# Two mixture-of-experts layers around an attention: fewer places per expert, down products turned round in the first layer

**Trace summary.** The page is one execution under the profiler, slowest core; times in us unless marked ns, Lnnn a source line. Parts: engine busy times, 40 slices in busy tenths (PEclk is TensorE's granted clock), DMA queues, the critical chain, the costliest instruction groups (busy, mean ns, idle before and its releaser), DMA issues.

```text
span 601.8 us, 10508 instructions
## 1 busy us (share of the span) xinstructions
PE 502.0 (83%) x3520; PEld 408.8 (68%) x3533; DVE 412.5 (69%) x1225; ACT 281.1 (47%) x663; POOL 203.0 (34%) x229
## 2 busy tenths in 40 slices
PE   0729999999999999339899989899987259799992
PEld 0729999999999999238545555455455259798882
DVE  3757788887887775175998767678235647777651
ACT  2413544445444452132336656466753036576771
POOL 6041053250522303457110541402110034757745
PEclk9999999999999999859998999899998559899997
DMA  8663365573645602224340310500002325656754
GB/s 314 193 188 133 106 160 143 164 203 125 158 134 169 192 8 27 31 74 104 80 126 4 61 48 2 109 3 2 2 0 71 107 67 137 153 130 169 170 122 47
DMA packets 48445, 63.73 MB, mean 106 GB/s; under 512 B 6832, under 2 KB 36080, under 8 KB 48368
## 3 DMA queue, kind: packets, MB, share of 16 engines
q1 hardware_dynamic: 37184, 47.02, 25.1%
q0 software_dynamic: 11200, 15.94, 14.7%
HBM read 45.84 MB, written 11.60 MB: 95 GB/s over the span
## 4 chain that ended last, share of the span: by engine, by line
PE 64%; DVE 16%; DMA 7%; ACT 4%; issue 4%; SPq 2%; POOL 2%; POOLq 0%; ACTq 0%; DVEq 0%
PE banks L696 23%; PE banks L745 10%; PE banks L981 6%; PE banks L960 5%; PE banks L1000 5%; PE banks L749 5%; PE banks L729 2%; SPq L398 2%; DVE w_lo L1303 2%; DMA got<-rows,from_row 2%; PE banks L702 2%; DVE banks L1555 2%; DVE hot L1295 2%; ACT gated_y L1112 2%; PE banks L1028 1%
## 5 line engine op out<-in xcount | busy, mean ns | idle before, releaser
L1303 DVE TENSOR_TENSOR w_lo<-stage,w_hi 128x512 fp32r<-128x512 f32 (+1 forms) x200 | 90.7, 504 | 20.3 <-ACT w_hi L1056 19.6
L696 PE MATMUL banks<-xg_hi,w_hi 128*128 128x320 f32 (+2 forms) x328 | 82.3, 333 | 4.4 <-DVE xg_lo L1433 2.2
L631 POOL DMA_INDIRECT res<-gated_y,to_row x24 | 37.9, 1579 | 138.0 <-ACT gated_y L1112 114.5
L1056 ACT ACTIVATE w_hi<-stage 128x512 fp32r<-128x512 f32 (+1 forms) x200 | 83.6, 485 | 0.6 <-DMA stage<-in_w 0.6
L586 POOL DMA_INDIRECT got<-rows,from_row x50 | 52.3, 1046 | 89.9 <-DMA rows<-rows 56.4
L745 PE MATMUL banks<-w_hi,a_hi 128*128 128x256 f32 (+1 forms) x296 | 78.6, 295 | 3.0 <-DVE a_hi L1403 1.8
L1178 ACT ACTIVATE probs<-banks 128x512 f32<-128x512 f32 (+3 forms) x128 | 57.9, 506 | 43.1 <-PE banks L981 42.2
L696 PE MATMUL banks<-xg_lo,w_hi 128*128 128x320 f32 (+2 forms) x328 | 77.7, 319 | 0.0
L696 PE MATMUL banks<-xg_hi,w_lo 128*128 128x320 f32 (+2 forms) x328 | 77.7, 318 | 0.0
L960 PE MATMUL banks<-k_st,q_st 128*128 128x512 f32 (+2 forms) x192 | 68.5, 400 | 7.0 <-DMA q_st<-qk_lo 3.7
L745 PE MATMUL banks<-w_lo,a_hi 128*128 128x256 f32 (+1 forms) x296 | 74.1, 280 | 0.0
(11 more groups left out here) (194 smaller groups left out, 820.5 us busy)
## 6 DMA issues: line engine op xcount, KB each, us to landing
stage<-in_w SPq DMA_DIRECT2D x48, 512.0 KB, 5.7
stage<-in_ffn_w SPq DMA_DIRECT2D x36, 256.0 KB, 3.8
rows<-rows SPq DMA_DIRECT2D x2, 1056.0 KB, 5.4
q_st<-qk_hi SPq DMA_DIRECT2D x12, 128.0 KB
k_st<-qk_hi POOLq DMA_DIRECT2D x18, 64.0 KB, 3.8
xT<-in_xT SPq DMA_DIRECT2D x2, 512.0 KB, 4.1
tok<-res SPq DMA_DIRECT2D x2, 512.0 KB, 4.4
out<-tok SPq DMA_DIRECT2D x1, 1024.0 KB, 4.4
```

Of the source, the lines that this page charges most:

```text
L631: pool.indirect_dma_start(res_d, bass.IndirectOffsetOnAxis(to_row[:, par, t:t + 1], 0), gated_y[:, par, t, :], None, compute_op=ALU.add).t ...
L696: last = pe.matmul(out, w, x, start=start and i == 0, stop=stop and i == len(terms) - 1)
L1056: ins = act.activation(dst, src, ACT.Copy)
L1303: ins = dve.tensor_tensor(lo, src, f32(hi), ALU.subtract)
```

**Starting point.**

| | before |
|---|---|
| time, median of 3 | 601.49 us (599.21 to 602.1) |
| profiled execution: time, span | 603.44 us, 601.8 us |
| TensorE matmul busy | 502.0 us (83%) |
| TensorE weight load busy | 408.8 us (68%) |
| VectorE busy | 412.5 us (69%) |
| ScalarE busy | 281.1 us (47%) |
| GpSimd busy | 203.0 us (34%) |
| mean granted TensorE clock | 0.94 |
| chain that ended last | PE 64%, DVE 16%, DMA 7%, ACT 4% |

**Task.**

```python
# first layer: E, H, F = 8, 256, 1024
h = jnp.einsum('zsbh,ehf->ezsbf', x, w1)
g = jnp.einsum('zsbh,ehf->ezsbf', x, w3)
y = jnp.einsum('ezsbf,efh->ezsbh', jax.nn.silu(h) * g, w2)
out = jnp.einsum('ezsbh,zsbe->zsbh', y, ew)          # ew: two non-zero gates per token
# second layer: 8 experts, 256 -> 512 -> 256
for e in range(NUM_EXPERTS):
    h = jax.nn.gelu(xf @ w1r[:, e, :], approximate=False)
    out = out + gate[:, e:e + 1] * (h @ w2r[e])
```

**Modification.** The first layer gets 288 places instead of 320. Its down products change roles: before, the activations were the stationary operand and the 256 weight columns moved (one set of three matmuls for each of three tiles); now the weights are stationary and 288 places move (one set for each of two halves of the 256 channels). The sums then lie channel by place. ScalarE copies them to SBUF in the first slice of the next pass, TensorE turns them back with six transposes before the down products of the second slice, and ScalarE scales them by the gates after that slice's silu. The second layer gets 352 places instead of 384, and its ninth pass 128 instead of 256. The third tile of a pass gathers, finds and scatters only its real rows (32 in the first layer, 96 in the second) instead of 128. Some semaphores are merged and three fills at the start go away.

```diff
-    L0 = Moe("l0", w1_d.shape[2], True, 5 * P // 2)
-    L1 = Moe("l1", v1_d.shape[1] // E, False, 3 * P, 2 * P)
+    L0 = Moe("l0", w1_d.shape[2], True, 9 * P // 4)
+    L1 = Moe("l1", v1_d.shape[1] // E, False, 11 * P // 4, P)
...
+    y_sum = at("y_sum", [P, KC, L0.nb], F32, PROBS + KC * 3 * C * 4)
...
+    def y_turned(t):
+
+        return bank[6][:, t * C:(t + 1) * C] if t < 2 else bank[7][:, C:2 * C]
...
-            for t, _ in m.tiles_of(e):
-                pool.indirect_dma_start(got[:, par, t, :], None, rows_d,
-                                        bass.IndirectOffsetOnAxis(from_row[:, par, t:t + 1], 0)
+            for t, n in m.tiles_of(e):
+                pool.indirect_dma_start(got[0:n, par, t, :], None, rows_d,
+                                        bass.IndirectOffsetOnAxis(from_row[0:n, par, t:t + 1], 0)
                                         ).then_inc(s[f"gathered{par}"], 16)
...
-                for t, _ in m.tiles_of(e):
-                    pool.indirect_dma_start(res_d, bass.IndirectOffsetOnAxis(to_row[:, par, t:t + 1], 0),
-                                            gated_y[:, par, t, :], None, compute_op=ALU.add
+                for t, n in m.tiles_of(e):
+                    pool.indirect_dma_start(res_d, bass.IndirectOffsetOnAxis(to_row[0:n, par, t:t + 1], 0),
+                                            gated_y[0:n, par, t, :], None, compute_op=ALU.add
                                             ).then_inc(s["added"], 16)
...
+        def down_sums(m, n, f, par, wait_lo):
+
+            cols = m.ups * P
+            for k in range(KC):
+                c = slice(cols + k * P, cols + (k + 1) * P)
+                for i, w in enumerate((w_lo, w_hi)):
+                    pe.matmul(bank[4 + k][:, 0:n], w[:, f, c], a_hi[:, par, 0:n], start=f == 0 and i == 0, stop=False)
+            wait_lo()
+            for k in range(KC):
+                mm = pe.matmul(bank[4 + k][:, 0:n], w_hi[:, f, cols + k * P:cols + (k + 1) * P], a_lo[:, par, 0:n],
+                               start=False, stop=f == m.nf - 1)
+            return mm
...
-                if f == 0:
+                if f == 0 and m.gated:
+                    pe.wait_ge(s["y_out"], KC * e)
+                elif f == 0:
                     pe.wait_ge(s["gy_ready"], e + 1)
...
+                if m.gated:
+                    mm = down_sums(m, m.nb, f, f % 2, lo_ready)
+                else:
+                    mm = down_products(m, m.tiles_of(e), f, f % 2, lo_ready)
+                mm.then_inc(s["a_free"], 1)
+
+            def turn_sums(e, located):
+
+                pe.wait_ge(s["y_out"], KC * (e + 1))
+                pe.wait_ge(s["gy_ready"], e + 1)
+                pe.wait_ge(s["from_ready"], located)
+                for t, n in m.tiles:
+                    for k in range(KC):
+                        mm = pe.transpose(y_turned(t)[0:n, k * P:(k + 1) * P],
+                                          y_sum[:, k, t * P:t * P + n], ident[:, :])
+                mm.then_inc(s["y_turned"], 1)
...
+                    if m.gated and e and f == 1:
+                        turn_sums(e - 1, located)
                     down(e, f)
...
+            if m.gated:
+                turn_sums(m.passes - 1, m.passes)
             pe.wait_ge(s["gy_ready"], m.passes + 1)
...
+            def sums_out(e):
+
+                act.wait_ge(s["a_free"], (e + 2) * m.nf)
+                if e:
+                    act.wait_ge(s["y_turned"], e)
+                for k in range(KC):
+                    act.activation(y_sum[:, k, :], bank[4 + k][:, 0:m.nb], ACT.Copy).then_inc(s["y_out"], 1)
+
             def gated_outputs(e, par):
 
-                act.wait_ge(s["a_free"], (e + 2) * m.nf)
+                if m.gated:
+                    act.wait_ge(s["y_turned"], e + 1)
+                else:
+                    act.wait_ge(s["a_free"], (e + 2) * m.nf)
                 act.wait_ge(s["gy_free"], e + 1)
                 act.wait_ge(s["gates"], e + 1)
                 for t, rows_n in m.tiles_of(e):
-                    ins = act.activation(gated_y[0:rows_n, par, t, :], bank[4 + t][0:rows_n, 0:C], ACT.Copy,
+                    y = y_turned(t) if m.gated else bank[4 + t][:, 0:C]
+                    ins = act.activation(gated_y[0:rows_n, par, t, :], y[0:rows_n, :], ACT.Copy,
                                          scale=gate_of[0:rows_n, par, t:t + 1])
...
                     stage(e, f)
+                    if f == 1 and m.gated and not first:
+                        gated_outputs(e - 1, 1 - par)
                     if f == 0:
-                        if not first:
+                        if not first and m.gated:
+                            sums_out(e - 1)
+                        elif not first:
                             gated_outputs(e - 1, 1 - par)
                         split_hi(m, e, m.nf - 2)
                         split_hi(m, e, m.nf - 1)
...
+            if m.gated:
+                sums_out(m.passes - 1)
             gated_outputs(m.passes - 1, (m.passes - 1) % 2)
```

More of the change, by code:

```diff
@@ L291, in build @@
         sem("group_ready"), sem("spare_ready"), sem("consts_ready"))
-    gn_stats, gn_mean, gn_var, gn_std = sem("gn_stats"), sem("gn_mean"), sem("gn_var"), sem("gn_std")
+    gn_stats, gn_mean, gn_scale = sem("gn_stats"), sem("gn_mean"), sem("gn_scale")
     normed, xnT_ready, turned, rows_copied = sem("normed"), sem("xnT_ready"), sem("turned"), sem("rows_copied")
@@ L306, in build @@
             "up_done", "up_free", "a_hi_done", "a_ready", "a_free", "gy_ready",
-            "added", "all_added", "gy_free") + (("sil_done",) if m.gated else ())}
+            "added", "all_added", "gy_free") + (("sil_done", "y_out", "y_turned") if m.gated else ())}
         moe_sems[m.name].update({"o_" + n: sem(f"{m.name}_o_{n}") for n in (
@@ L313, in build @@
             + (("sil_done", "left") if m.gated else ())})
-    wqkv_hi_done, wqkv_lo_done = sem("wqkv_hi_done"), sem("wqkv_lo_done")
+    wqkv_parts = sem("wqkv_parts")
     proj_mm, proj_hi, proj_free = sem("proj_mm"), sem("proj_hi"), sem("proj_free")
@@ L550, in _ @@
         pool.memset(gated_o[:, :, :], 0.0).then_inc(spare_ready, 1)
-        pool.memset(hot[:, :, L0.nb:NB], 0.0)
-        pool.memset(hot_o[:, :, L0.nb:NB], 0.0)
-        link(pool.memset(gated_y[:, :, NT - 1, :], 0.0))
         link(pool.memset(ident[:, :], 0.0))
@@ L596, in further @@
             pool.sem_inc(dma_go, 1)
-            for t in range(NT):
-                pool.indirect_dma_start(got_o[:, t, :], None, rows_d,
-                                        bass.IndirectOffsetOnAxis(from_row_o[:, t:t + 1], 0)
+            for t, n in m.tiles:
+                pool.indirect_dma_start(got_o[0:n, t, :], None, rows_d,
+                                        bass.IndirectOffsetOnAxis(from_row_o[0:n, t:t + 1], 0)
                                         ).then_inc(s["o_gathered"], 16)
@@ L603, in further @@
             pool.sem_inc(dma_go, 1)
-            for t in range(NT):
-                pool.indirect_dma_start(res_d, bass.IndirectOffsetOnAxis(to_row_o[:, t:t + 1], 0),
-                                        gated_o[:, t, :], None, compute_op=ALU.add
+            for t, n in m.tiles:
+                pool.indirect_dma_start(res_d, bass.IndirectOffsetOnAxis(to_row_o[0:n, t:t + 1], 0),
+                                        gated_o[0:n, t, :], None, compute_op=ALU.add
                                         ).then_inc(s["o_added"], 16)
@@ L716, in rank, with find @@
             mm.then_inc(ranked, 1)
-        def find(out, one_hot, tiles=NT):
-            for t in range(tiles):
+        def find(out, one_hot, tiles):
+            for t, n in tiles:
                 for tt in range(TT):
-                    mm = pe.matmul(out[:, 2 * t:2 * t + 2], one_hot[:, tt, t * P:(t + 1) * P],
+                    mm = pe.matmul(out[0:n, 2 * t:2 * t + 2], one_hot[:, tt, t * P:t * P + n],
                                    token_of[:, tt, :], start=tt == 0, stop=tt == TT - 1)
@@ L761, in further @@
             pe.wait_ge(s["o_hot_ready"], q + 1)
-            find(bank[7], hot_o).then_inc(s["o_found"], 1)
+            find(bank[7], hot_o, m.tiles).then_inc(s["o_found"], 1)
             pe.wait_ge(s["o_from_ready"], q + 1)
@@ L792, in down @@
             def down(e, f):
-                if f == 0:
+                if f == 0 and m.gated:
+                    pe.wait_ge(s["y_out"], KC * e)
+                elif f == 0:
                     pe.wait_ge(s["gy_ready"], e + 1)
                 pe.wait_ge(s["a_hi_done"], e * m.nf + f + 1)
-                down_products(m, m.tiles_of(e), f, f % 2, lambda: pe.wait_ge(s["a_ready"], e * m.nf + f + 3)
-                              ).then_inc(s["a_free"], 1)
+                lo_ready = lambda: pe.wait_ge(s["a_ready"], e * m.nf + f + 3)
+                if m.gated:
[7 more added lines that the diff above has]
+                pe.wait_ge(s["from_ready"], located)
+                for t, n in m.tiles:
```

(32 more changed lines are left out.)

**Effect.** New time over old: 0.9619, so faster.

| | before | changed |
|---|---|---|
| time, median | 601.2 us (599.21 to 602.1) | 577.82 us (576.82 to 580.79) |
| ratio, with 95% interval | | 0.9619 (0.9583 to 0.9654) |
| profiled execution: time, span | 603.44 us, 601.8 us | 577.41 us, 575.5 us |

The changed kernel is 23.4 us faster.

A forecast was written before the change was run, and what follows sets the result against it. TensorE was taken to set the first layer's pace: 28 - 10.5 - 1 - 3 = 13.5 us gained there, plus 4.7 us in the second layer, 18 us in all, giving 584 us, between 576 and 594.

The forecast's parts named there:

- 0.44 us a slice: First layer, TensorE: twelve ups cost 0.17 us less and six downs 0.27 us less per slice, 28 us over 64 slices.
- TensorE to lead all through a pass: First layer: TensorE sets the pace, so the 28 us saved over 64 slices are all on the path.
- the price of the turns: First layer: three turns take about 0.65 us, so six transposes per pass cost 1.3 us, 10.5 us over eight passes.
- 0.4 us of new wait on seven passes: Second slice of a first-layer pass: ScalarE scales 1.2 us of sums before the next silu, 3 us of new wait in all.
- The terms at the layer's end and in the second layer: First layer's end: two copies and a handover cost about 1 us; second layer: 2.8 us and 1.9 us gained, 4.7 us.
- The way to a slower kernel: An expert over 288 tokens (or two over 352 in the second layer) adds a block, some 50 us, near 635 us.

**Why the forecast was right, and where it was mis-sized.**

The main cause of the gain is TensorE time per slice in the first layer, where TensorE is never far from fully used (its matmuls are busy 24.86 of 25 us from 120 us on before the change): 2.40 us instead of 2.82 us between slices, 64 times. The forecast was 0.44 us a slice, from a price of 0.46 ns per column that matmuls of 320 and 256 columns shared; the traces show 0.42 us (1.76 to 1.60 us for the ups, 1.06 to 0.80 us for the downs). This step held almost to the number. It took TensorE to lead all through a pass; in the second and third slice it waited for VectorE before, 0.24 and 0.40 us, and still these slices got shorter: from the first slice's up products, behind the one-hot matmuls, to the third slice's down products it is 8.02 us before and 7.33 us after, with the turns in it.

The larger half of it is the change of roles in the down products. With them alone put back the kernel took 590.42 us instead of 577.82 us, so that the roles are worth 12.6 us, after their turns are paid. With the second layer's places alone put back it took 582.95 us, so these are worth 5.1 us. What is left of the 601.57 us that the kernel before took beside these two runs (median of seven), some 6 us, goes to the first layer's 288 places and the rest of the change; no run puts that part back alone. In the traces, the stretch from the first up products to the last scatter of the first layer is 207.3 us before, 199.8 us with the old down products at 288 places, and 187.45 us in the changed kernel: 7.5 us for the places and the rest, 12.35 us for the roles.

The step that was mis-sized is the price of the turns. The forecast took 0.65 us for three turns from a row of the kernel before, made 1.3 us for six of it, and charged 10.5 us for eight passes. Those 0.65 us hold a gap of 0.17 us ahead of the third turn, which the row in the forecast did not show; six in a row in the changed kernel take 0.67 us.

```profile
134.93 0.13 PEld L729 LDWEIGHTS banks<-ident,got 64*128 64x128 f32 x1 [0.17 <-issue]
```

With every sum turned twice the kernel took 581.89 us instead of 577.82 us, 4.1 us more or 0.51 us a round, and its trace shows 5.2 us more in the first layer, 0.66 us a round; the attention of that execution happened to be 2.0 us shorter. So the term should have been 4 to 5 us, not 10.5. The Trainium skill (TensorE: Matmul & The Clock Gate, Part 4: PE-mode transpose) gives about 275 ns for a 128 by 128 transpose in a kernel, of bf16; the records of these float32 turns are 272 ns long too (median of 48), but they overlap, and their starts lie 0.11 us apart. The spacing is the price, not the length.

The second mis-sized term is 0.4 us of new wait on seven passes, 3 us, for scaling the turned sums in the second slice, ahead of the next silu. The scaling is there and the silu is late by it, yet TensorE's waits for VectorE in the second and third slice went from 0.24 and 0.40 us (the forecast put the 0.40 in the second) to none and 0.26 us: before, the product of the third slice had stood behind VectorE's one-hots, and all but 0.51 us of the silu's delay falls into the time that those take. Together the two terms are 8 to 9 us too dear; that covers the 6.2 us by which the time came out under the forecast of 584 us, and the 1 us or so by which the slices gave less than forecast. What is over, 1 to 2 us, is less than the runs of one kernel differ by (576.82 to 580.79 us). Both costs were off to the same side, and the time lies near the low end of the forecast's range of 576 to 594 us.

The terms at the layer's end and in the second layer held. From the start of the last slice's up products to the last scatter of the first layer it is 11.4 us (219.64 to 231.02 us), 1.2 us more than before (241.34 to 251.54 us). That counts the last turns (0.6 us) and the shorter up and down products (0.4 us) too, so that 1.0 us is left for the two copies and the handover, 1 us in the forecast; 0.8 us came back because the scatter lands sooner.

```profile
241.34 1.77 PE banks L696 x12
```

The second layer gave 5.1 us (4.7 forecast), and its trace has 1.9 us of that in the one scatter less to issue at the very end, as forecast. The way to a slower kernel, an expert with more than 288 tokens (or two of the second layer with more than 352) and so a block behind the passes, did not happen: the trace has 24 scatters in the first layer, three for each of eight passes, and 25 in the second, and nothing behind them. So no run shows the 50 us that the forecast gave such a block.

**What to carry to other kernels.**

Where the stationary side of a product ends in a short tile (three tiles of 128, 128 and 64 places, each paying for 256 columns; with 32 places in the third, nine matmuls still took 1.05 us against 1.06), make it the moving operand and let the weights, in blocks of 128 columns, be stationary; then TensorE pays for the places that the pass has (six matmuls of 288, 0.80 us), and a turn of the sums once a pass, 0.67 us against eight slices of 0.25 us gained, is cheap beside it. Price an instruction that will come in a row by the spacing of starts in a row, not by its length or by a row with gaps in it. Put new work where an engine already waits for another, but count on no more than the length of that wait: without turns TensorE waited 0.34 us at their place, and a second round of turns there cost its full 0.66 us in the trace.

**What the runs showed of the hardware.**

The same attention took 202.5 us before, 202.4 us after, and 196.7 us when the first layer's third tile gathered and scattered 128 rows again, with a mean granted clock of 0.95, 0.95 and 0.98; TensorE's matmuls were busy 4.7 us less in the last than in the changed kernel (177.90 against 182.61 us), which is most of the difference. The windows view of TensorE alone, at two places of the attention in the changed kernel and then in that run (stretch, length, busy us, clock, DMA share, GB/s):

```profile
287.00:297.00 10.00, 8.71 (x46) 0.99 0.07 23
297.00:301.00 4.00, 4.00 (x12) 0.61 0.00 0
...
318.00:328.00 10.00, 8.53 (x60) 1.00 0.70 154
328.00:336.00 8.00, 6.64 (x42) 0.79 0.06 14
```

```profile
288.00:298.00 10.00, 9.00 (x42) 1.00 0.01 3
298.00:302.00 4.00, 4.00 (x18) 1.00 0.00 0
...
318.00:328.00 10.00, 7.13 (x53) 1.00 0.74 162
328.00:336.00 8.00, 7.99 (x57) 1.00 0.01 2
```

In the changed kernel the clock fell to its lower level (1.2 of 2.4 GHz) for most of four microseconds, after a stretch of ten in which TensorE had been busy for 8.71 us; in the other kernel it was busy for 9.00 us of the like stretch, and the clock did not fall. At the second place it fell in the next eight microseconds in the changed kernel (0.79), after 8.53 us busy of ten, and did not in the other after 7.13 us, so the busy time of these stretches alone does not tell the two apart. The kernels before and after lost such a piece three times in the middle and at the end of the attention, and so did the ones with the old down products and with the second layer put back; the one with every sum turned twice lost two, the one with 128 rows in the third tile none. Their attentions took 202.5, 202.4, 201.9, 201.8, 200.6 and 196.7 us. The Trainium skill (TensorE: Matmul & The Clock Gate, What's actually happening) says that the clock follows how busy TensorE was of late, and that where it turns at a kernel's start varies from run to run. These traces show falls far behind the start that one has and another has not; what decides between them they do not show. Each is one execution, so whether the work ahead of the attention or the execution itself made the difference stays open. Two kernels can therefore differ by several microseconds in a stage that neither changed, and a difference of that size is better read stage by stage than from the times alone.
